# A new order for the first group of a post-norm transformer layer, and a changed norm order in the later steps

### What is the reference?

```python
q, k = layernorm(q, q_gamma, q_beta), layernorm(k, k_gamma, k_beta)
masked = (col > row) | (row - col >= 512)
attn = softmax(where(masked, -inf, q @ k.T / 8)) @ v
x = layernorm(x + attn @ W_out + b_out)
h = x * rsqrt(mean(x * x) + 1e-6)
scale = 127 / max(abs(h))
hq = clip(round(h * scale), -128, 127) / scale
out = layernorm(x + hq @ (w_int8 * weight_scale).T + bias)
```

### What does the change do?

- x of the first group is loaded as f32 by SyncE's queue in four quarters, into the room of `wo`; ScalarE casts each quarter, and the first `z` runs quarter by quarter. The masks get a semaphore of their own.
- The f32 weight pieces have four stages, the two new ones in the room of `wf`. VectorE does all centring alone; mean and subtraction are split, and `bvr` is built at the start.
- Steps 0 to 7 take the paired order: `z` in two banks, one logarithm for both variances. The two first units of scores of step 0 are moved ahead of the loop. ScalarE evicts the first 12 pieces of V in place of the first 4, and the two halves of the bias fold lie in steps 5 and 6.
- In steps 8 to 28 VectorE's `first_norm` comes before `abs_max` and V's eviction, ScalarE takes the variances before `quant_scale`, and GpSimd adds the second bias one step later.

```diff
-FOLD = 6
+FOLD = (5, 6)
-        wst = [xh_all[:, i * 2048:(i + 1) * 2048] for i in range(2)]
+        wst = [a[:, i * 2048:(i + 1) * 2048] for a in (xh_all, wf_raw.bitcast(F32)) for i in range(2)]
...  SyncE
-                    e.wait_ge(s_xT0, 16)
-                if c >= 2:
-                    e.wait_ge(s_cen, c - 1)
-                    e.wait_ge(s_cen2, c - 1)
+                    for q in range(4):
+                        e.dma_start(out=xst[:, 2 * q:2 * q + 2], in_=d_xT[0][:, 2 * q:2 * q + 2]
+                                    ).then_inc(s_xst[q], 16)
+                    e.dma_start(out=cb, in_=d_cb).then_inc(s_cb, 16)
+                if c >= 4:
+                    e.wait_ge(s_cen, c - 3)
...  TensorE, before the loop
-            z(0, 0)
-            z(0, 1)
+            z_first()
+            e.wait_ge(s_cb, 16)
             var(0, 0)
...
             v(*v_unit(0))
             v(*v_unit(1))
+            scores(0, 0)
+            scores(0, 1)
             guard(1)
+            v(*v_unit(2))
+            v(*v_unit(3))
             var(2, 0)
             var(2, 1)
-            v(*v_unit(2))
-            v(*v_unit(3))
+            e.wait_ge(s_cr, 2)
+            shift(1)
...  TensorE, steps 0 to 7 (the old loop over j is dropped)
+            for s in range(8):
+                n = chunk(s)
+                if s:
+                    scores(s, 0)
+                    scores(s, 1)
+                z(n, 0)
+                z(n, 1)
+                scores(s, 2)
+                for vu in v_units(s):
+                    v(*vu)
+                guard(n - 1)
+                pv(s, 0)
+                pv(s, 1)
+                if s in FOLD:
+                    fold(FOLD.index(s))
+                var(n, 0)
+                var(n, 1)
+                pv(s, 2)
+                e.wait_ge(s_cr, n)
+                shift(n - 1)
...  VectorE, steps 0 to 7
+                if s < 8:
+                    shift_queries(m2)
                     scale_q(m1)
+                    queries(m1)
+                    keys(m1)
+                    if s + 4 < 8:
+                        centre(s + 4, 0)
+                    if s:
+                        attn_out(s - 1)
+                    if s + 4 < 8:
+                        centre(s + 4, 1)
+                    guard_max(m1)
...
+                    if s + 5 < 8:
+                        mean_w(s + 5)
+                    continue
...  VectorE, steps 8 to 28
                     attn_out(s - 1)
+                    if tb is not None:
+                        first_norm(tb)
                     if tc is not None:
                         abs_max(tc)
...
-                    if tb is not None:
-                        first_norm(tb)
...  ScalarE
+            for q in range(4):
+                e.wait_ge(s_xst[q], 16)
+                e.copy(out=xT[0][:, 2 * q:2 * q + 2], in_=xst[:, 2 * q:2 * q + 2]).then_inc(s_xc, 1)
...
                     if tb is not None:
                         first_norm(tb)
                         rms(tb)
+                        ln_vars(n)
                     if tc is not None:
                         quant_scale(tc, s)
-                    ln_vars(n)
+                    if tb is None:
+                        ln_vars(n)
...  GpSimd: its centre() is dropped
-                tx, tg = proj_tile(s + 1), proj_tile(s - 2)
+                tx, tg = proj_tile(s + 1), proj_tile(s - 3)
```

More of the change, by code:

```diff
@@ L27 @@
 NKEY = 63
-ALONE = 4
-FOLD = 6
+FOLD = (5, 6)
 LATE = NP - 3
@@ L34 @@
 TAIL = NT - 4
-PAIRED = 8
+FIRST_V = 12
 U_R4 = ([(4, 0, 0, 4)], "diag0")
@@ L125, in build_nc @@
         wv = sb("wv_s", [128, 8 * E], BF16).rearrange("p (k n) -> p k n", n=E)
-        wo = sb("wo_s", [128, 8 * E], BF16).rearrange("p (k n) -> p k n", n=E)
-        wf = sb("wf_s", [128, 8 * E], BF16).rearrange("p (k n) -> p k n", n=E)
+        wo_raw = sb("wo_s", [128, 8 * E], BF16)
+        wf_raw = sb("wf_s", [128, 8 * E], BF16)
+        wo = wo_raw.rearrange("p (k n) -> p k n", n=E)
+        wf = wf_raw.rearrange("p (k n) -> p k n", n=E)
+        xst = wo_raw.bitcast(F32).rearrange("p (k n) -> p k n", n=512)
         xT = [sb("xT%d" % i, [128, 8 * 512], BF16).rearrange("p (k n) -> p k n", n=512)
@@ L176, in build_nc @@
         d1 = ps("d1", [128, 512], F32)
-        s_const = sem("const_in")
-        s_wst = [sem("wst_in%d" % i) for i in range(2)]
+        s_const, s_cb = sem("const_in"), sem("masks_in")
+        s_wst = [sem("wst_in%d" % i) for i in range(4)]
         s_xT = [sem("xT_in%d" % i) for i in range(2)]
-        s_xT0 = sem("xT_in_first_half")
+        s_xst = [sem("x_in_quarter%d" % i) for i in range(4)]
         s_wv = [sem("wv_in%d" % i) for i in range(2)]
@@ L225, in build_nc @@
         s_ac = sem("act_step")
+        s_xc = sem("xT_cast")
         s_zb = sem("zb_ready")
@@ L251, in half @@
             return ap[:, h * 512:(h + 1) * 512]
-        def paired(n):
-            return PAIRED + 3 <= n < NP
         def z_name(n, i):
-            return "d1" if paired(n) and i == 1 else "d0"
+            return "d1" if i == 1 else "d0"
         def z_bank(n, i):
@@ L274, in var_bank @@
         def var_bank(n, i):
-            if paired(n):
-                return half(sc[1], i)
-            return d0 if n < 3 else d1
+            return half(sc[1], i) if n >= 2 else ov[i]
         def v_bank(u):
@@ L352, in z @@
                 if i == 0:
-                    if n:
-                        e.wait_ge(s_xT[g % 2], 16 * (g // 2 + 1))
-                    else:
-                        e.wait_ge(s_xT0, 16)
-                    if g == 0:
+                    if g:
+                        e.wait_ge(s_xT[g % 2], 16 * ((g + 1) // 2))
+                    else:
                         e.wait_ge(s_cen, c + 1)
-                        e.wait_ge(s_cen2, c + 1)
                 for k in range(8):
-                    if n == 0 and i == 0 and k == 4:
-                        e.wait_ge(s_xT[0], 16)
                     m = e.matmul(z_bank(n, i), wqk[:, c, k, i * 128:(i + 1) * 128], xT[g % 2][:, k, :],
@@ L367, in z, with z_first @@
                     free[z_name(n, i)] = (s_zb, 2 * n + i + 1)
+            def z_first():
+                e.wait_ge(s_cen, 1)
+                for q in range(4):
+                    e.wait_ge(s_xc, q + 1)
+                    for i in range(2):
+                        for k in (2 * q, 2 * q + 1):
+                            m = e.matmul(z_bank(0, i), wqk[:, 0, k, i * 128:(i + 1) * 128],
+                                         xT[0][:, k, :], start=(k == 0), stop=(k == 7))
+                        if q == 3:
+                            m.then_inc(s_z, 1)
             def var(n, i):
-                bank = "sc1" if paired(n) else "d0" if n < 3 else "d1"
-                if i == 0 or not paired(n):
+                bank = "sc1" if n >= 2 else "ov%d" % i
+                if i == 0 or n < 2:
                     take(bank)
@@ L395, in v @@
             def v(u, g, i, hf):
[L396 to L401, removed]
+                bank = "d0" if u >= 4 else "ov%d" % (u % 2)
+                take(bank)
+                if u % 8 == 0 and g:
+                    e.wait_ge(s_xT[g % 2], 16 * ((g + 1) // 2))
                 if u % 4 == 0 and g == 0:
@@ L407, in v @@
                 m.then_inc(s_V, 1)
-                if u >= 4:
-                    free["d0"] = (s_vev, u - 3)
+                free[bank] = (s_vev0, u + 1) if u < FIRST_V else (s_vev, u - FIRST_V + 1)
             def proj(t, hf):
@@ L459, in pv @@
                         e.wait_ge(s_at, p)
-                    if p < 4:
-                        e.wait_ge(s_vev0, 4)
+                    last_v = 8 * g + 4 * (c // 4) + 4
+                    if last_v <= FIRST_V:
+                        e.wait_ge(s_vev0, last_v)
                     else:
-                        e.wait_ge(s_vev, 8 * g + 4 * (c // 4))
+                        e.wait_ge(s_vev, last_v - FIRST_V)
                 e.wait_ge(s_pm, k + 1)
@@ L510, in project @@
                     ffn(tf, hf)
-            for s in range(PAIRED):
-                n = chunk(s)
[L514 to L548, removed]
@@ L551, in tensor_program, with fold @@
-            for s in range(PAIRED, LATE):
+            def fold(hf):
+                take("d0")
+                e.wait_ge(s_wo, 16)
+                e.wait_ge(s_pre, 2)
+                for k in range(8):
+                    m = e.matmul(d0, bvr[:, k, :], half(wo[:, k], hf), start=(k == 0), stop=(k == 7))
+                m.then_inc(s_bmm, 1)
+                free["d0"] = (s_bo, hf + 1)
+            for s in range(8):
+                n = chunk(s)
+                if s:
[16 more added lines that the diff above has]
+                shift(n - 1)
@@ L552, in tensor_program @@
+            for s in range(8, LATE):
                 n = chunk(s)
@@ L554, in tensor_program @@
                 scores(s, 1)
[L555 to L558, removed]
+                if s > 8:
                     pv(s - 1, 3)
```

(155 more changed lines are left out.)

28 lines of the change are left out of this document (5 added, 23 removed).

### What did one profiled run look like?

How to read it: one execution, slowest core, us unless ns; L and a number is a source line. 1 busy time by engine, 2 the same in 40 slices (tenths; PEclk the granted TensorE clock), 3 DMA queues, 4 the chain that set the end, 5 groups by cost and what they waited for, 6 DMA issues and landing times.

```text
span 541.3 us, 10577 instructions; the slowest of 8 cores (537.5 to 541.3 us)
## 1 busy us (share of the span) xinstructions
PE 454.7 (84%) x2994; PEld 200.1 (37%) x2994; DVE 379.4 (70%) x629; ACT 354.4 (65%) x489; POOL 351.2 (65%) x422
## 2 busy tenths in 40 slices
PE   0358778778799999999999999999999997698573
PEld 0123233333344444444444444444444443234231
DVE  0657988664556788886776788776777877756974
ACT  0144465666466888876677888877678889554563
POOL 1053688666387787786777888776777877655331
PEclk9998899999999999999999999999999999999898
DMA  7487842999300000252211000132220003222103
GB/s 155 137 171 133 205 108 48 168 175 180 64 1 2 1 21 22 38 118 84 75 55 65 1 21 20 21 99 79 79 78 3 21 21 22 70 108 101 54 1 156
DMA packets 22295, 40.31 MB, mean 74 GB/s; under 512 B 13664, under 2 KB 15968, under 8 KB 20576
## 3 DMA queue, kind: packets, MB, share of 16 engines
q1 hardware_dynamic: 18864, 28.63, 17.2%
q0 software_dynamic: 3376, 11.01, 14.0%
HBM read 39.11 MB, written 8.39 MB: 88 GB/s over the span
## 4 chain that ended last, share of the span: by engine, by line
PE 50%; DVE 18%; issue 16%; ACT 7%; DMA 4%; POOL 4%; DVEq 1%; ACTq 0%; SPq 0%; POOLq 0%
PE d L363 15%; PE d L405 8%; PE ov L473 7%; PE d L430 4%; PE sc L447 4%; PE d L418 3%; DMA cb_s<-cb 3%; PE sc L629 2%; POOL bd L1309 2%; PE sc L363 2%; DVE nrm L696 2%; DVE xh L818 2%; DVE wmean L679 2%; ACT lnv L1058 1%; DVE gmax L732 1%
## 5 line engine op out<-in xcount | busy, mean ns | idle before, releaser
L1283 POOL TENSOR_TENSOR pT<-pT,cb_s 128x256 bf16<-128x256 bf16 x176 | 143.7, 836 | 42.6 <-ACT pT L1071 41.8
L1071 ACT ACTIVATE pT<-sc 128x1024 bf16<-128x1024 f32 x136 | 133.8, 1019 | 42.0 <-PE sc L447 27.5
L363 PE MATMUL d<-xT,wqk_s 128*128 128x512 bf16 x464 | 107.7, 383 | 11.8 <-ACT zbq L1047 8.7
L1309 POOL TENSOR_SCALAR bd<-kT,hv 128x63 bf16<-128x63 bf16 (+1 forms) x128 | 60.6, 488 | 45.1 <-DVE kT L719 45.1
L473 PE MATMUL ov<-pT,vt 128*64 128x512 bf16 (+1 forms) x448 | 66.0, 308 | 2.9 <-POOL pT L1283 2.9
L363 PEld LDWEIGHTS d<-xT,wqk_s 128*128 128x128 bf16 x464 | 42.7, 98 | 66.8 <-issue 21.2
L473 PE MATMUL ov<-pT,ones 128*64 128x512 bf16 (+1 forms) x448 | 59.3, 299 | 0.0
L1316 POOL TENSOR_TENSOR xh<-xh,fb_s 128x1024 f32<-128x1024 f32 x16 | 34.1, 2130 | 33.2 <-DVE q L809 19.9
L405 PE MATMUL d<-wv_s,xT 128*128 128x512 bf16 x224 | 53.1, 380 | 2.9 <-ACT zbk L1047 2.7
L447 PE MATMUL sc<-qa,kT 64*128 64x512 bf16 (+1 forms) x448 | 49.5, 302 | 5.3 <-ACT lnv L1058 4.0
L756 DVE CAST vt<-d 128x512 bf16<-128x512 f32 x28 | 19.3, 690 | 40.6 <-PE d L405 40.6
(11 more groups left out here) (115 smaller groups left out, 763.3 us busy)
## 6 DMA issues: line engine op xcount, KB each, us to landing
xh<-wqk SPq DMA_DIRECT2D x8, 1024.0 KB, 6.9
xh<-x SPq DMA_DIRECT2D x16, 512.0 KB, 3.6
out<-xh SPq DMA_DIRECT2D x16, 512.0 KB, 2.8
xT<-xT POOLq DMA_DIRECT2D x3, 1024.0 KB, 13.8
wv_s<-wv POOLq DMA_DIRECT2D x2, 1024.0 KB, 15.1
wo_s<-wo POOLq DMA_DIRECT2D x1, 2048.0 KB, 25.5
wf_s<-w POOLq DMA_DIRECT2D x1, 2048.0 KB, 20.5
xT<-xT POOLq DMA_DIRECT2D x2, 512.0 KB, 13.1
```

The costliest lines, as they stand in the source:

```text
L363: m = e.matmul(z_bank(n, i), wqk[:, c, k, i * 128:(i + 1) * 128], xT[g % 2][:, k, :], start=(k == 0), stop=(k == 7))
L1071: e.activation(out=pT[k % 4], in_=sc[sc_index(p, u)], func=AF.Exp).then_inc(s_exp, 1)
L1283: return e.tensor_mul(both(t, c0, c1), both(t, c0, c1), mb)
L1309: m = e.tensor_scalar(out=dst[:, i0:i1, :], in0=src[:, at[i0]:at[i0] + i1 - i0, 0:NKEY], scalar1=gkh[h], scalar2=kaph[h], op0=ALU.mult, op ...
```

### How long did it take before?

| what | value |
|---|---|
| median of 3 runs | 542.18 us (542.15 to 599.03) |
| the profiled execution, its time | 542.81 us |
| its span on the slowest core (cores: 537.5 to 541.3) | 541.3 us |
| granted clock of the cores | 0.973 to 0.977 |
| PE busy | 454.7 us (84%) |
| VectorE (DVE) busy | 379.4 us (70%) |
| ScalarE (ACT) busy | 354.4 us (65%) |
| GpSimd (POOL) busy | 351.2 us (65%) |

### What was predicted before the run?

Bounds: late constants and weights at the start, ScalarE's eviction of the shared bank in steps 0 to 7, TensorE later. 542 - 6 - 10 - 1 = 525 us, 8 times in 10 between 512 and 537.

### What happened to the run time?

Run time went up by 0.94%.

The changed kernel takes 547.38 us (median of 4 runs) against 542.31 us (median of 4): the ratio is 1.0094, with a 95% interval of 1.0081 to 1.0107. It is slower, by about 5 us. The profiled execution has a span of 545.8 us on its slowest core, 541.2 to 545.8 us over the cores. The granted clock is lower: 0.948 to 0.972 over the cores, where it was 0.973 to 0.977.

A forecast was written before the change was run, and what follows sets the result against it.

The forecast's parts named there:

- the start: Before the loop: small constants leave x's queue, two more weight stages; z of chunk 3 begins 6 us sooner.
- the later steps: After step 7: TensorE has 5.3 us idle in 200, of which the norm order may recover 1 us.
- the second term: Steps 0 to 7: two banks end z's eviction waits; 1.3 us a step, 10 us in all.
- The 12.3 us a step: Steps 0 to 7 before the change: 98.3 us for eight steps, of which about 8.7 us each is TensorE work.
- The strongest way to the other side: Steps 0 to 3: f32 x delays pieces 1 to 3, VectorE centring alone sets over 13 us; 545 us (slower: 0.04).

The follow-up runs named there:

- the chain cut: Changed kernel with the guard behind the variances, both squares ahead of the guard's keys, and each shift one step after its guard: 537.08 us, ratio to before 0.991.

### Why was the prediction wrong?

The prediction was 525 us, faster by 17 us: 6 us from the start, 10 us from steps 0 to 7, 1 us from the later steps. The kernel took 547.4 us, 5 us more than before and above the range of 512 to 537 us. The step that failed is the second term: "with two banks the eviction waits go", TensorE's 8.7 us of work then fills a step better, and each step becomes 1.3 us shorter. The sum put at nothing the wait for GpSimd's keys of the guard, and the chain of other engines that stands behind them.

- **The main cause of the loss is that VectorE's subtraction holds up the guard's keys, and that the new order makes TensorE wait for them.** The guard is the matmul that bounds the scores of a chunk; its keys (`bd`) are a scaled copy that GpSimd makes. VectorE now subtracts the means of a whole weight piece in steps 0 to 3 just when GpSimd forms these keys. They take 3.70 us there and 1.77 us in steps without the subtraction; before, with half a piece subtracted beside them, they took 2.71 us in step 2. The new order has the guard ahead of the next variance, and TensorE waited 11.8 us for the keys in steps 0 to 3, 2.5 us before. With the subtraction moved to the end of GpSimd's steps, and TensorE's order as in the change, the keys took 1.77 us again, the wait was 6.6 us and the kernel took 542.1 us, against 541.3 us for the kernel before in the same series (ratio 1.0012): the loss is gone, and no gain is left.
- **The eviction waits did go, and the gain still did not come, because the new order closes a chain.** Before, TensorE waited 6.0 us for ScalarE's eviction of z between 56 and 112 us; afterwards this wait is gone. But now the guard of a chunk, VectorE's maximum over it and the shift (the matmul that takes the bound on to the queries) all stand in one step, ahead of the next z; the old order had the shift behind the first half of the next step's z. Steps 4 and 7 hold neither a subtraction nor a fold: they took 10.9 and 11.1 us, where 10 was forecast (10.5 and 11.5 us before). With the guard moved behind the variances and the shift one step later, and VectorE's subtraction left where it was, they took 9.3 and 10.1 us and the kernel 537.1 us, 0.9% less than the kernel before (ratio 0.989 to 0.993). By the two ratios that is 9 to 10 us less than the changed kernel (an estimate, as the two were measured in different series). I had costed the order of TensorE by the bank it frees, and not looked at which chain the new order closes. Moving the shift alone was not run.
- **The 12.3 us a step from which the term was reckoned is a mean that hides where the room was.** Before, step 0 took 14.4 us and step 6, with both folds, 15.8 us; the other six took 10.5 to 11.6 us, and at the forecast's own 10 to 10.5 us a step had only 6 us to give. Steps 0 to 7 took 102.7 us in place of 98.1 (medians over the cores), where 88 were forecast, and step 0 did not move.
- **One move alone did not help.** With the guard behind the variances, and GpSimd's second square ahead of the guard's keys, the kernel took 547.0 us: the variance came sooner, and TensorE waited 1.4 us at the guard and 1.2 us at the shift in a step instead. Without the move on GpSimd it took 548.3 us. Only with the shift moved too did the kernel gain.
- **The collision costs in the old order too.** With VectorE's centring alone put into the kernel before, it took 545.7 us, 0.65% more (0.39 to 0.91%), and TensorE waited 5.6 us for the guard's keys between 70 and 110 us, 1.7 us in the kernel before, where GpSimd did half of the subtraction itself.
- **The strongest way to the other side came near in number, in part by luck.** It had f32 x delay weight pieces 1 to 3, and VectorE, alone at the centring, set steps 0 to 3 at over 13 us, for 545 us; these steps measured 13.3 to 14.4 us. But the pieces were not late: VectorE began on them at 19.6, 27.2 and 35.1 us on the profiled core, at 23.1, 36.0 and 48.0 us before. And VectorE did not set the steps by the amount of its work: it stood idle 4.6 us in steps 1 to 3, its subtraction done, waiting for the guard, and with the chain cut the same work fitted into steps of 12.1 to 13.0 us. It held up GpSimd's work. The Trainium skill (SBUF — State Buffer, "Who interferes with whom") says that a VectorE instruction with two SBUF inputs contends with a GpSimd instruction that reads SBUF, and that a reduction does not. The traces agree: the subtraction has two such inputs and `bd` took 3.70 us beside it, 1.77 us without, while two subtractions by GpSimd beside VectorE's 2.28 us reduction took 3.75 us, twice the 1.90 us of a single one in the kernel before.
- **The clock made the stalls dearer.** In one core, two steps with the same 3.70 us for the keys took 12.57 and 14.74 us; the granted clock was 0.98 and 0.78, and the matmuls busy 9.11 and 11.08 us. TensorE had stood 3.10 us at the guard in the first step and 3.66 us in the second. The Trainium skill (TensorE: Matmul & The Clock Gate, "HAM oscillation — how this bites in real kernels") says that idle gaps between bursts of matmuls bring the clock down; these rows agree. The length of one stall does not settle it: with the subtraction on GpSimd the clock was 0.87 in steps 1 and 2 (medians over the cores), though no wait at the guard was longer than 2.3 us on the profiled core. Between 55 and 112 us the granted clock was 0.83 to 0.91 over the eight cores of the changed kernel, and 0.97 to 1.00 before and with the chain cut. In steps 1 to 3 the matmuls were busy 30.1 us, 27.0 us before (medians over the cores), and these steps took 6.5 us longer; so I estimate that about half of what they lost is matmuls at the lower clock.
- **The start was right up to z of chunk 2, and its term 5 us too large.** I forecast z of chunk 3 6 us sooner; it came 0.7 us sooner (median of the cores). The first centring did begin 9.2 us sooner, and z of chunk 2 ended 7.7 us sooner on the profiled core. Then TensorE waited 4.9 us for V's weights, which GpSimd had asked for at 22.2 us, with weight pieces of SyncE still in flight; the sum had no term for them. With two pieces held back until V's weights had landed, z of chunk 3 came 5.8 us sooner than in the changed kernel.
- **The later steps gave nothing that can be seen.** From z of step 8 to the end it took 385.1 us, 385.7 us before, where I had 1 us; the cores of the changed kernel alone differ by 2.9 us, and the new norm order was not run by itself.

Both repairs of steps 0 to 7 together, and either with V's weights first, were not run; how far the three gains add up stays open.

### What carries over to other kernels?

Before moving to an order that fills the banks better, write down for each engine that works in order which chain of other engines must end before its next long stretch, and look for a place that gives that chain more slack (here one step more was worth 9 to 10 us); a bank that is free was worth nothing here behind such a wait. When work moves from GpSimd to VectorE, look at which GpSimd instructions it will run beside, not only at VectorE's busy share. When loads are pulled ahead, check the next load that is wanted behind them: the wait for V's weights took back nearly all that the sooner weight pieces had won here.

### What did the runs show of the hardware?

- The collision of VectorE's subtraction with GpSimd's work goes both ways. Beside GpSimd's `bd`, one half of VectorE's subtraction took 2.06 us; in the run with the chain cut, where it started at the same time as GpSimd's square of the keys, it took 1.21 us and the square 2.09 us in place of 1.04.
- In one core TensorE's granted clock was 0.98 over a step with a stall of 3.10 us at the guard and 0.78 over the next, with one of 3.66 us; the second step was 2.2 us longer.
- The load of the first half of V's weights (1 MB) by GpSimd's queue, asked for at 22.2 us while SyncE's weight pieces were in flight, took 22.0 us to land on the profiled core. With two of those pieces held back the two halves took 10.5 and 11.2 us on core 4, and V began at 36.9 to 39.6 us over the cores, in place of 43.9 to 45.7 us.
